# Routed expert stages: where the weight and activation splits run, five staging halves, bf16 slot lists, routing weights carried with the token rows

### What does this kernel compute?

```python
logits = xn @ gate_w                      # [2048, 8]
v, i = top_k(logits, 2);  c = softmax(v)  # two experts, two weights a token
# block 0:  y = sum_k c_k * (gelu(xn @ w1[i_k]) @ w2[i_k])          w1 [8,256,1024], w2 [8,1024,256]
# block 3:  y = sum_k c_k * ((silu(xn @ wa[i_k]) * (xn @ wb[i_k])) @ w2[i_k])   hidden 512
x = x + y
```

### What was edited?

- GpSimd no longer splits w2; VectorE does. GpSimd's order per group is now: fetch w1 and w2 of g+2, scatter g-1, gather g+2.
- Five staging halves instead of three (the narrow attention weights move to the low end of Wraw).
- Block 0: gelu runs twice on ScalarE, once to float32 and once rounded to the high part. Block 3: ScalarE casts the product to the high part. VectorE's cast goes.
- The slot lists (one-hot matrices at_lo and at_hi) are bf16; the slot number is a sum of two exact parts, one of which ScalarE writes.
- The routing weights no longer go through the slot lists: two extra columns of the token rows hold c0 and c1 - c0, are stored by an own DMA, and come back with the gather. VectorE forms the weight of a slot per group.

```diff
-        RAW = (Wff[:, 0:2048], Wff[:, 2048:4096], Wraw[:, 3072:5120])
+        ROW = D + 2
+        RAW = (Wff[:, 0:2048], Wff[:, 2048:4096], Wraw[:, 2048:4096], Wraw[:, 4096:6144], Wraw[:, 6144:8192])
...
-            st.at_lo = early(f"{name}_atlo", [P, 2 * T, P], F32)
+            st.at_lo = early(f"{name}_atlo", [P, 2 * T, P], BF16)
+            st.at_hi = early(f"{name}_athi", [P, 2 * T, 2, NS], BF16)
...
+            sp.wait_ge(*sg.at("router_steps", ROUTE_WEIGHED))
+            sp.dma_start(st.rows.rearrange("(t p) c -> p t c", p=P)[:, :, D:ROW], st.XN[:, :, D:ROW]).then_inc(sg("c_stored"), 16)
...
+            act.wait_ge(*sg.at("router_steps", ROUTE_MASKED))
+            act.activation(st.at_hi[:, :, 1, :], st.mask[:, :, :], ACT.Copy, scale=const("part1")).then_inc(sg("rexp"), 1)
...
                         act.activation(st.g32[:, n % 2, :], PS[:, 2 * (n % 2), :], ACT.Silu).then_inc(sg("silu_done"), 1)
+                        if n >= 4:
+                            act.wait_ge(*sg.at("g2_done", n - 3))
+                        act.wait_ge(*sg.at("act_done", n + 1))
+                        act.activation(st.hT[0][:, n % 4, :], st.h32[:, n % 2, :], ACT.Copy).then_inc(sg("hi_done"), 1)
                     else:
...
-                        act.activation(st.h32[:, n % 2, :], PS[:, n % 4, :], ACT.Gelu).then_inc(sg("act_done"), 1)
+                        act.activation(st.h32[:, n % 2, :], PS[:, n % 4, :], ACT.Gelu)
+                        if n >= 4:
+                            act.wait_ge(*sg.at("g2_done", n - 3))
+                        act.activation(st.hT[0][:, n % 4, :], PS[:, n % 4, :], ACT.Gelu).then_inc(sg("act_done"), 1)
...
             def tokens(g):
                 dve.wait_ge(*sg.at("xt_hi", g + 1))
+                i = g * SUB
+                dve.tensor_tensor(st.cs[:, i:i + SUB], st.kth[:, i:i + SUB], st.xs[g % 2][:, :, D + 1], ALU.mult).then_inc(sg("xs_read"), 1)
+                dve.wait_ge(*sg.at("xs_read", 2 * g + 1))
+                dve.tensor_tensor(st.cs[:, i:i + SUB], st.cs[:, i:i + SUB], st.xs[g % 2][:, :, D], ALU.add).then_inc(sg("xs_read"), 1)
...
-                dve.wait_ge(*sg.at("act_done", n + 1))
-                if n >= 4:
-                    dve.wait_ge(*sg.at("g2_done", n - 3))
-                dve.tensor_copy(st.hT[0][:, n % 4, :], st.h32[:, n % 2, :]).then_inc(sg("hi_done"), 1)
-                dve.wait_ge(*sg.at("hi_done", n + 1))
+                dve.wait_ge(*(sg.at("hi_done", n + 1) if sw else sg.at("act_done", n + 1)))
...
                 if j == min(1, nu - 1) and g + 1 < NG:
                     tokens(g + 1)
+                if j == min(2, nu - 1) and g + 1 < NG:
+                    weights(g + 1, 1)
...
             def gather(g):
                 if g >= 2:
-                    pool.wait_ge(*sg.at("xt_full", g - 1))
+                    pool.wait_ge(*sg.at("xs_read", 2 * (g - 1)))
...
             for g in range(NG):
-                if g + 1 < NG:
-                    fetch(g + 1, 1)
                 if g + 2 < NG:
                     fetch(g + 2, 0)
-                    gather(g + 2)
+                    fetch(g + 2, 1)
                 if g:
                     scatter(g - 1)
-                if g + 1 < NG:
-                    split(g + 1)
+                if g + 2 < NG:
+                    gather(g + 2)
             scatter(NG - 1)
```

More of the change, by code:

```diff
@@ L37 @@
                 ("causal", P), ("cos", BT * 16), ("sin", BT * 16), ("order", E), ("before", P), ("segment", E * T), ("group", 23), ("place", P), ("tile", 46),
-                ("dest", 2 * T), ("part", 1)]
+                ("dest", 2 * T), ("part", 1), ("part1", 1)]
 CONST, _at = {}, 0
@@ L617, in program @@
         LAGS = 2
-        RAW = (Wff[:, 0:2048], Wff[:, 2048:4096], Wraw[:, 3072:5120])
-        ROUTE_GAP, ROUTE_CHOSEN, ROUTE_STEPS = 8, 13, 44
+        RAW = (Wff[:, 0:2048], Wff[:, 2048:4096], Wraw[:, 2048:4096], Wraw[:, 4096:6144], Wraw[:, 6144:8192])
+        ROUTE_GAP, ROUTE_CHOSEN, ROUTE_WEIGHED, ROUTE_MASKED, ROUTE_STEPS = 8, 13, 16, 38, 43
         class Pick:
@@ L630, in pick_buffers @@
             st.f1 = f1
-            st.rows = nc.dram_tensor(f"{name}_rows", (B * S, D), F32).ap()
+            st.rows = nc.dram_tensor(f"{name}_rows", (B * S, ROW), F32).ap()
             st.back = nc.dram_tensor(f"{name}_back", (2 * B * S, D), F32).ap()
             low = Arena(nc, XH_AT)
-            st.XN = low(f"{name}_XN", [P, T, D], F32)
-            st.xs = [low(f"{name}_xs{u}", [P, SUB, D], F32) for u in range(2)]
+            st.XN = low(f"{name}_XN", [P, T, ROW], F32)
+            st.xs = [low(f"{name}_xs{u}", [P, SUB, ROW], F32) for u in range(2)]
             st.xT = [[low(f"{name}_xT{x}{u}", [P, DC, G], F32R) for x in "hl"] for u in range(2)]
@@ L643, in pick_buffers @@
             early = Arena(nc, at + 2 * DC * f1 * 4)
-            st.at_lo = early(f"{name}_atlo", [P, 2 * T, P], F32)
+            st.at_lo = early(f"{name}_atlo", [P, 2 * T, P], BF16)
+            st.at_hi = early(f"{name}_athi", [P, 2 * T, 2, NS], BF16)
             assert early.at <= at + 4 * DC * f1 * 4
-            st.at_hi = Wraw[:, 3072:3072 + 2 * T * 2 * NS].rearrange("p (a f s) -> p a f s", a=2 * T, f=2)
             rt = Arena(nc, ar.at)
@@ L651, in pick_buffers @@
             st.m1, st.m2, st.mx, st.e2, st.sc = (rt(f"{name}_{n}", [P, T], F32) for n in ("m1", "m2", "mx", "e2", "sc"))
-            st.c, st.pos, st.phi, st.plo = (rt(f"{name}_{n}", [P, 2, T], F32) for n in ("c", "pos", "phi", "plo"))
+            st.pos, st.phi, st.plo = (rt(f"{name}_{n}", [P, 2, T], F32) for n in ("pos", "phi", "plo"))
             st.kG, st.ge, st.gs = (rt(f"{name}_{n}", [P, E], F32) for n in ("kG", "ge", "gs"))
             st.cmp = rt(f"{name}_cmp", [P, NG, E], F32)
+            st.mask = rt(f"{name}_mask", [P, 2 * T, NS], BF16)
             st.eg = rt(f"{name}_eg", [P, NG], F32)
-            st.none, st.far = (rt(f"{name}_{n}", [P, NS], F32) for n in ("none", "far"))
+            st.none, st.far, st.d = (rt(f"{name}_{n}", [P, NS], F32) for n in ("none", "far", "d"))
             st.hT = [ar(f"{name}_h{x}", [P, 4, 2 * G], F32R) for x in "hl"]
@@ L661, in pick_buffers @@
             ar.at = max(ar.at, rt.at)
-            st.cs = ar(f"{name}_cs", [P, NS], F32)
+            st.cs, st.kth = (ar(f"{name}_{n}", [P, NS], F32) for n in ("cs", "kth"))
             st.to, st.of = (ar(f"{name}_{n}", [P, NS], I32) for n in ("to", "of"))
@@ L666, in pick_buffers @@
             units = NG * st.nu
-            halves = [16 * ((2 * NG - k + 2) // 3) for k in range(3)]
+            halves = {f"raw_loaded{k}": 16 * ((2 * NG - k + 4) // 5) for k in range(5)}
             norm = norm_signals.stage(dict(
@@ L671, in pick_buffers @@
             moe = moe_signals.stage(dict(
-                router_steps=ROUTE_STEPS, rexp=1, own_added=B * (src is not X), g1_done=units, act_done=units, silu_done=units * swiglu,
-                hi_done=units, lo_done=units, g2_done=units), norm, credited=True)
+                router_steps=ROUTE_STEPS, rexp=2, own_added=B * (src is not X), g1_done=units, act_done=units, silu_done=units * swiglu,
+                hi_done=units * swiglu, lo_done=units, g2_done=units), norm, credited=True)
             st.sig = pick_signals.stage(dict(
-                row_loaded=16 * bool(gamma), xn_stored=16 * B, picked=3, counted=2, spread=4,
-                raw_loaded0=halves[0], raw_loaded1=halves[1], raw_loaded2=halves[2], w1_hi=NG, w2_hi=NG, w1_lo=NG, w2_lo=NG,
+                row_loaded=16 * bool(gamma), xn_stored=16 * B, picked=3, counted=2, spread=5, xs_read=2 * NG,
+                **halves, w1_hi=NG, w2_hi=NG, w1_lo=NG, w2_lo=NG, c_stored=16,
                 xs_loaded0=16 * SUB * ((NG + 1) // 2), xs_loaded1=16 * SUB * (NG // 2), xt_full=NG, xt_hi=NG, xt_lo=NG,
@@ L686, in raw_part @@
             n = (DC * st.f1, st.nf * D)[k]
-            return RAW[h % 3][:, 0:n], st.sig.at(f"raw_loaded{h % 3}", 16 * (h // 3) + 16)
+            return RAW[h % 5][:, 0:n], st.sig.at(f"raw_loaded{h % 5}", 16 * (h // 5) + 16)
         def pick_sync(sp, st):
@@ L695, in pick_sync @@
                 sp.wait_ge(*sg.at("xn_ready", BT * (b + 1)))
-                sp.dma_start(st.rows[b * S:(b + 1) * S, :].rearrange("(t p) c -> p t c", p=P), st.XN[:, b * BT:(b + 1) * BT, :])\
+                sp.dma_start(st.rows[b * S:(b + 1) * S, :].rearrange("(t p) c -> p t c", p=P)[:, :, 0:D], st.XN[:, b * BT:(b + 1) * BT, 0:D])\
                     .then_inc(sg("xn_stored"), 16)
+            sp.wait_ge(*sg.at("router_steps", ROUTE_WEIGHED))
+            sp.dma_start(st.rows.rearrange("(t p) c -> p t c", p=P)[:, :, D:ROW], st.XN[:, :, D:ROW]).then_inc(sg("c_stored"), 16)
         def pick_sync_end(sp, st):
@@ L735, in pick_tensor @@
                 if a % (T // 2) == 0:
-                    pe.wait_ge(*sg.at("spread", a // (T // 2) + 1))
+                    pe.wait_ge(*sg.at("spread", a // (T // 2) + 2))
+                if a == 0:
```

(69 more changed lines are left out.)

### What does the profiler show before the change?

One profiled execution on the slowest core, in us unless ns is written; L12 is line 12 of the kernel. 1 busy time (PEld: TensorE's weight loads), 2 busy tenths in 40 slices (PEclk: granted clock), 3 DMA queues, 4 the chain that ended last, 5 costly groups with the idle time before them and its releaser, 6 DMA issues.

```text
span 3481.8 us, 39014 instructions
## 1 busy us (share of the span) xinstructions
PE 2568.8 (74%) x13950; PEld 2044.1 (59%) x13954; DVE 1618.8 (46%) x2425; ACT 1036.5 (30%) x1542; POOL 965.9 (28%) x606
## 2 busy tenths in 40 slices
PE   5786788846624367867999999998675899566664
PEld 3665688834312246656888888887343444466664
DVE  3323688843373543234554555545433553443333
ACT  2322344422223433321222222222322355222221
POOL 4111588832202141123110111100421100054443
PEclk8997799968856678977999999999787798677876
DMA  2001355520010000001000001000000000133333
GB/s 90 0 0 38 138 181 180 177 73 0 3 73 0 0 0 0 0 0 49 25 12 12 24 24 44 0 0 0 0 0 8 1 2 3 42 119 113 116 120 123
DMA packets 47894, 156.02 MB, mean 45 GB/s; under 512 B 9379, under 2 KB 26544, under 8 KB 35889
## 3 DMA queue, kind: packets, MB, share of 16 engines
q0 software_dynamic: 22080, 104.89, 8.8%
q1 hardware_dynamic: 25712, 49.77, 4.2%
HBM read 139.68 MB, written 18.35 MB: 45 GB/s over the span
## 4 chain that ended last, share of the span: by engine, by line
PE 52%; DVE 21%; POOL 8%; issue 8%; DMA 6%; ACT 4%; SPq 1%; DVEq 1%; POOLq 0%; ACTq 0%
PE PS L523 10%; PE PS L509 10%; PE PS L1227 4%; PE PS L1217 4%; DMA Wff<-in_L_w,L3f_wi 3%; DVE L0f_hh L975 3%; PE PS L1162 2%; DVE small L1339 2%; PE PS L1178 2%; PE PS L784 2%; PE PS L767 2%; PE PS L1886 2%; PE PS L1191 2%; DMA Wraw<-in_L_w,L3f_wi 2%; POOL L3f_back L1028 2%
## 5 line engine op out<-in xcount | busy, mean ns | idle before, releaser
L564 ACT ACTIVATE L2f_h<-PS,cols 128x512 f32<-128x512 f32 x256 | 175.8, 690 | 568.1 <-PE PS L509 568.0
L523 PE MATMUL PS<-L2f_w2h,L2f_hh 128*128 128x256 f32 x1024 | 295.7, 289 | 47.2 <-DVE L2f_hl L598 47.2
L523 PE MATMUL PS<-L2f_w2h,L2f_hl 128*128 128x256 f32 x1024 | 293.6, 287 | 0.0
L523 PE MATMUL PS<-L2f_w2l,L2f_hh 128*128 128x256 f32 x1024 | 293.4, 286 | 0.0
L596 DVE CAST L2f_hh<-L2f_h 128x512 fp32r<-128x512 f32 x256 | 125.0, 488 | 297.9 <-ACT L2f_h L564 295.9
L523 PEld LDWEIGHTS PS<-L2f_w2h,L2f_hh 128*128 128x128 f32 x1024 | 198.5, 194 | 62.8 <-issue 40.1
L598 DVE TENSOR_TENSOR L2f_hl<-L2f_h,L2f_hh 128x512 fp32r<-128x512 f32 x256 | 228.2, 891 | 8.8
L509 PE MATMUL PS<-xh,L2f_w1h 128*128 x512 | 207.8, 406 | 1.2 <-DVE X L578 1.2
L509 PE MATMUL PS<-xl,L2f_w1h 128*128 x512 | 206.2, 403 | 0.0
L509 PE MATMUL PS<-xh,L2f_w1l 128*128 x512 | 204.7, 400 | 0.0
L523 PEld LDWEIGHTS PS<-L2f_w2l,L2f_hh 128*128 128x128 f32 x1024 | 199.4, 195 | 7.9
(11 more groups left out here) (495 smaller groups left out, 6870.1 us busy)
## 6 DMA issues: line engine op xcount, KB each, us to landing
Wff<-in_L_w SPq DMA_DIRECT2D x18, 1024.0 KB, 4.9
Wraw<-in_L_wkv SPq DMA_DIRECT2D x2, 2048.0 KB, 7.8
L0f_z<-L0f_back SPq DMA_DIRECT2D x8, 512.0 KB, 7.4
L3f_z<-L3f_back SPq DMA_DIRECT2D x8, 512.0 KB, 7.5
X<-in_x SPq DMA_DIRECT2D x1, 2048.0 KB, 10.2
Wraw<-in_L_wq SPq DMA_DIRECT2D x2, 1024.0 KB, 9.8
Wraw<-in_L_wo SPq DMA_DIRECT2D x2, 1024.0 KB, 11.9
L0f_rows<-L0f_XN SPq DMA_DIRECT2D x4, 512.0 KB, 4.1
```

Of the source, the lines that this page charges most:

```text
L523: mm = pe.matmul(out, st.hT[hi][:, fc % RING, i * P:(i + 1) * P], st.w2[u][wi][:, fc, :], start=(fc == 0 and i % 2 == 0 and k == 0), stop= ...
L564: act.activation(st.h32[:, fc % RING, :], PS[:, fc % RING, :], ACT.Gelu, bias=bias)\
```

### What were the times without the change?

| | us |
|---|---|
| median of 3 runs | 3475.21 (3475.13 to 3477.76) |
| profiled execution | 3483.62, span 3481.8 |
| PE / PEld busy | 2568.8 (74%) / 2044.1 (59%) |
| DVE / ACT / POOL busy | 1618.8 (46%) / 1036.5 (30%) / 965.9 (28%) |
| DMA | 156.02 MB, mean 45 GB/s |
| mean granted TensorE clock | 0.828 |

### What happened to the run time?

Run time went up by 4.0%.

The changed kernel takes 3614.39 us (3612.99 to 3616.53, 4 runs) against 3475.17 us before: a ratio of 1.0399, 95% interval 1.0381 to 1.0417. It is slower by 139 us. The profiled span went from 3481.8 to 3611.2 us (the profiled execution of the kernel before lay 8 us above its median), the mean granted TensorE clock from 0.828 to 0.820.

A forecast was written before the change was run, and what follows sets the result against it. It took TensorE's waits as the cost: for gelu's low half in block 0, for rows and token split in a serial chain in block 3. With set-up, 3475 - 35 - 75 - 16 = 3349 us, range 3300 to 3405.

The forecast's parts named there:

- with five halves and no split on GpSimd the fetches run two groups ahead: Block 3: staging and GpSimd's order no longer tie fetches and gathers to an older group's outputs; part of the 75 us.
- The idle time of 35 us for the low half of gelu's output: Block 0: TensorE's 35.8 us wait, laid to VectorE's cast and GpSimd's w2 split, goes nearly whole: 35 us.
- Block 3 at 13 instead of 16.4 us a group, 75 us less: Last expert stage: a remaining serial chain takes about 13 us a group instead of 16.4; over 23 groups 75 us.
- The chain that was worked out: Block 3: first product, silu, product, cast, token cast, token split, next first product, w1 split in between: about 13 us.
- the old program tied fetches to the outputs of an older group: Block 3: GpSimd's program order and three staging halves tie each fetch and gather to an older group's outputs.
- VectorE at 9 and ScalarE at 10.1 us a group of block 0: Per 256 slots VectorE goes from about 11.8 to 9 us, ScalarE from 7.7 to 10.1, both below TensorE's 13.
- The set-up, 16 us less: Each stage's set-up: one TensorE pass over slot lists instead of two, one VectorE operation to ScalarE; 8 us a stage.
- The 8-byte writes: Writes of the routing weights, beside the routing's other steps: should be hidden.
- The way to the other side: Both stages: ScalarE and VectorE, handing units to and fro, bind at 15 and 17 us a group; near 3490; slower 0.03.

### Why was the prediction wrong?

The prediction was 3349 us, faster by 126; the kernel was slower by 139 us, at 3614.39 against 3475.17 us.

The main cause is one step of GpSimd's program that stood in the change and was never priced: the gather for group g+2 moved from ahead of the scatter of group g-1 to behind it. The scatter waits for that group's outputs. So a gather, which needs only a free buffer and a list of slots, waits for the end of an older group. TensorE turns the gathered rows ahead of products that the next outputs need, and that closes a ring: outputs, two scatters, two gathers, landing, turn, products, gelu, outputs. Its length sets the time of a group, 18.48 us in block 0 (14.04 before) and 19.86 in block 3 (17.33 before). With the gather put back ahead of the scatter and nothing else altered, the kernel took 3319.49 us, 295 us less than the changed kernel. With only that move made in the old kernel, it took 3550.72 instead of 3478 us; most of this came in block 3, where the new ring through the token rows and a longer form of an old one through the weights took turns.

Point by point:

- For block 3 the prediction said that "with five halves and no split on GpSimd the fetches run two groups ahead": this is the step that failed. It held for the weights and was taken to hold for the token rows, whose gather comes behind the scatter; for block 0 no wait for rows was put into the sum at all. TensorE's wait for gathered rows went from 6.8 to 114.9 us in block 0 and from 59.2 to 186.3 us in block 3. The prediction had quoted 59.2 us as a wait that would shrink.
- The idle time of 35 us for the low half of gelu's output goes: right. TensorE's wait for it fell from 35.8 to 0.0 us, and was 0.0 too with the gather put back ahead, so the new wait did not merely hide it. With that order the 22 groups of block 0 took 255.9 instead of 308.9 us, so 53 instead of 35 us. Idle time gave 33.5 us of this (TensorE was busy 275.04 of 309 us before and 255.51 of 256 then). The other 19.5 us are TensorE's own busy time for the same products. Its granted clock in the stage rose from 0.96 to 0.99, which by an estimate from these two numbers is 8 us; the rest of the 19.5 is open.
- Block 3 at 13 instead of 16.4 us a group, 75 us less: the size came true only with the gather put back ahead (13.78 against 17.33 us as measured before, 78 us less over 22 groups). The 75 is 3.4 us times 22; over the 23 groups that were written it would be 78. The chain that was worked out is there in part: first product, product, cast, token split and the w1 split are in it, the silu and the token cast are not, and in their place stand the second product (1.44 us), ScalarE's cast of w1 (1.91) and the low half (0.69).
- The prediction was right that the old program tied fetches to the outputs of an older group in block 3: a ring of 18.1 us ran through two scatters, the w2 split, the fetch and the weights' landing. The change took it apart and put another one, of 20.4 us, in its place.
- VectorE at 9 and ScalarE at 10.1 us a group of block 0: both sums were too high and changed nothing. With the gather put back ahead they were 7.9 and 8.8 us, below TensorE's 11.63.
- The set-up, 16 us less: up to the first token split of block 0 the kernel gained 10.3 us, and the part between the stages, which holds block 3's set-up and much else, 7.0 us. The size was right. TensorE's pass over the slot lists went from 64 matmuls and 14.0 us to 32 and 3.2 us in each stage. The 8-byte writes were hidden: in both stages what ended GpSimd's wait ahead of its first gather was VectorE's slot list.
- The way to the other side: ScalarE and VectorE as a serial bound, at about 3490 us. The direction came true and the mechanism did not. In block 0 VectorE was busy 82.99 and ScalarE 91.86 of 200 us, and with the same work on both the other order is 295 us faster.

A wait is not all that a ring costs. Keeping the wait for the outputs ahead of the gather but moving the two scatter issues behind it took the kernel to 3408.28 us. Taken out in this order, the issues and what hangs on them were 206 us and the wait itself 89 us.

### What carries over to other kernels?

When an instruction is moved behind another that waits in the same engine's program, it takes over that wait, whether it needs it or not: here TensorE's wait for the gathered rows of block 0 went from 6.8 to 114.9 us. For each line that a diff moves, write down what the line now stands behind, and follow that release back; if it comes from work that stands, on any engine, behind the use of what this line brought a group or two earlier, a ring is closed, and where the ring is longer than the busiest engine's work, its length is the new time of a group. Issue what feeds the pipe ahead of what drains it. When TensorE's busy share falls and no other engine is near full, look for the ring in the chain of waits.

### What did the runs show of the hardware?

**An indirect DMA's issue on GpSimd stretches while VectorE splits weights.** In the changed kernel VectorE's w2 split, and then the issue of a group's second scatter on GpSimd:

```profile
533.90 2.29 DVE L973 TENSOR_TENSOR L0f_w2l<-Wraw,L0f_w2h 128x2048 fp32r<-128x2048 f32 x1 [1.85 <-ACT L0f_w2h L824]
```

```profile
534.20 2.87 POOL L1049 DMA_INDIRECT L0f_back<-L0f_y,L0f_to  x1 [0.30 <-issue]
```

The issue that begins inside the split ends 0.88 us after the split's end (537.07 against 536.19), while an undisturbed one takes 1.02 us in all: it looks as if it had waited for the whole split and then run. It is so each time: of the indirect issues between 400 and 780 us, 40 began inside such a split, and all 40 ended 0.84 to 0.89 us after its end. Among them was the second scatter of each of the 20 groups in that stretch, 2.87 instead of 1.02 us and part of the ring; by an estimate from these two numbers and 22 groups that is 41 us of block 0's time. No run moved the splits alone, so this share of the 295 us was not measured. The Trainium skill, SBUF — State Buffer, section "Who interferes with whom", says that a VectorE instruction with two SBUF inputs contends with a GpSimd instruction that reads SBUF, and calls the port pair that they share an exclusive lock. The 40 issues agree with that. The same section reports that a probe did not show a `tensor_tensor` stalling a DMA; here one held up the issue of a DMA, 2.87 against 1.02 us, and the measurement decides.

**TensorE's clock falls inside the ring.** Granted clock is the first number behind POOL's:

```profile
543.90:546.30 2.40, 2.40 (x11) 2.40 (x12) 0.59 (x3) 0.60 (x1) 0.61 (x1) 0.50 0.87 283
546.90:549.90 3.00, 3.00 (x27) 3.00 (x26) 0.11 (x1) 1.23 (x3) 0.00 (x0) 1.00 0.93 380
```

After 5.12 us of idle time it ran at 0.50, the 1.2 GHz level, then at 1.00, the 2.4 GHz level. Twelve products took 2.20 us at first in block 0 and 2.56 in block 3, and 1.43 us where TensorE had not waited. In the kernel with the scatter issues moved behind the gather it had waited only 0.18 us; there the clock stayed at 1.00 and twelve products took 1.44 us. So each long wait for the rows lengthened the ring by more than its own time. The Trainium skill, TensorE: Matmul & The Clock Gate, section "What's actually happening", gives these two rates as the idle and the busy state of the clock gate; the rows agree.
